# Cross-attention on one core: scores of both sequences side by side, and one projection of keys ahead of two of the transposes of probabilities

### What is the reference?

```python
q = (layernorm(x) @ w_q)            # 32 x 128 x 1024, 16 heads of 64
k, v = ctx @ w_k, ctx @ w_v
attn = softmax(q @ k.T / 8)         # per head, 128 x 128
x = x + (attn @ v) @ w_o
```

### What was edited?

In PE's program, scores of tile 1 follow those of tile 0 at once, and scores of tile 3 those of tile 2. The projection k2 now stands ahead of the transposes of tile 0, and k0 ahead of those of tile 2; k3 and k1 stay behind them. The list `mid`, which sets the ring's banks, follows. The programs of the other engines are not touched.

```diff
         mid = ["trA3", "trB3", "q2", "q3", "AV3", "wo0",
-               "trA0", "trB0", "k2", "k3", "AV0", "wo1", "xT", "v01", "v11",
+               "k2", "trA0", "trB0", "k3", "AV0", "wo1", "xT", "v01", "v11",
                "cT", "trA1", "trB1", "q0", "q1", "AV1",
-               "trA2", "trB2", "k0", "k1", "AV2", "v00", "v10"]
+               "k0", "trA2", "trB2", "k1", "AV2", "v00", "v10"]
...
                 if it.cur:
                     scores(it, 0)
+                    scores(it, 1)
                 if it.prev:
                     turn_rows(it, 3)
...
                 if it.cur:
-                    scores(it, 1)
+                    project_T(it, "k", 2)
                     turn_rows(it, 0)
-                    project_T(it, "k", 2)
                     project_T(it, "k", 3)
                     attend(it, 0)
...
                 if it.cur:
                     scores(it, 2)
+                    scores(it, 3)
                     turn_rows(it, 1)
...
                 if it.cur:
                     attend(it, 1)
-                    scores(it, 3)
-                if it.cur:
-                    turn_rows(it, 2)
                 if it.nxt:
                     pe.wait_ge(cT_done, it.b + 2)
                     project_T(it, "k", 0)
+                if it.cur:
+                    turn_rows(it, 2)
                 if it.nxt:
                     project_T(it, "k", 1)
```

### Where does the old version spend its time?

One profiled execution on the slowest core, in us unless ns is written; L12 is line 12 of the kernel. 1 busy time (PEld: TensorE's weight loads), 2 busy tenths in 40 slices (PEclk: granted clock), 3 DMA queues, 4 the chain that ended last, 5 costly groups with the idle time before them and its releaser, 6 DMA issues. The chain is left out here.

```text
span 1620.1 us, 39879 instructions
## 1 busy us (share of the span) xinstructions
PE 1529.3 (94%) x12472; PEld 1406.8 (87%) x12473; DVE 1140.3 (70%) x2730; ACT 932.5 (58%) x2277; POOL 825.5 (51%) x766
## 2 busy tenths in 40 slices
PE   6899999999999999799999999999899779999994
PEld 5799999999999999789999899988799758888884
DVE  6788887878888886477777777778877674333553
ACT  4577777777777777444444444444366566645442
POOL 4488888878888887322222222222156574622221
PEclk9799999999999999789999999999999899999998
DMA  4221112111111121120000000000011423322453
GB/s 151 99 63 46 46 46 57 57 46 46 46 46 46 46 59 64 33 85 8 7 6 6 6 13 6 6 7 8 8 41 47 155 90 92 117 70 78 149 160 128
DMA packets 67431, 92.73 MB, mean 57 GB/s; under 512 B 7579, under 2 KB 56095, under 8 KB 67361
## 3 DMA queue, kind: packets, MB, share of 16 engines
q1 hardware_dynamic: 57664, 72.55, 15.0%
q0 software_dynamic: 6816, 16.86, 2.9%
q10 hardware_dynamic: 2880, 2.43, 0.4%
HBM read 59.67 MB, written 33.97 MB: 58 GB/s over the span
## 5 line engine op out<-in xcount | busy, mean ns | idle before, releaser
L1897 POOL TENSOR_TENSOR p<-p,rden 128x512 f32<-128x512 f32 x128 | 130.5, 1040 | 345.7 <-DVE rden L1753 345.7
L1241 POOL TENSOR_TENSOR t<-t 128x384 f32<-128x384 f32 x128 | 150.5, 1186 | 42.4 <-DVE t L1029 41.9
L2238 DVE TENSOR_TENSOR hT_lo<-ring,hT_hi 128x512 fp32r<-128x512 f32 x78 | 53.9, 691 | 160.4 <-ACT hT_hi L2154 157.2
L2314 POOL DMA_INDIRECT ys_dram<-y_out,idx_at x78 | 77.8, 997 | 170.2 <-ACT y_out L2166 153.6
L1641 ACT COPY pT<-ring 128x512 f32<-128x512 f32 x128 | 68.9, 590 | 110.1 <-PE ring L1543 109.7
L743 PE MATMUL ring<-wa_lo,xT_hi 128*128 128x384 f32 (+2 forms) x320 | 126.4, 395 | 5.5 <-ACT qkT L910 3.1
L775 PEld LDWEIGHTS ring<-v,aT 128*128 128x128 f32 x1024 | 125.0, 194 | 2.8 <-issue 1.6
L775 PE MATMUL ring<-v,aT 128*128 128x65 f32 x1024 | 123.9, 275 | 1.7 <-ACT aT L889 1.1
L1247 POOL TENSOR_TENSOR f_sb<-var_y,pow_half 128x8 f32<-128x8 f32 x64 | 114.9, 1796 | 9.9 <-DVE var_y L1059 9.8
L1631 ACT ACTIVATE p<-p 128x512 f32<-128x512 f32 x128 | 81.1, 634 | 63.2 <-DVE p L1742 62.3
L745 PE MATMUL ring<-wa_hi,xT_hi 128*128 128x384 f32 (+2 forms) x320 | 115.1, 360 | 0.0
(11 more groups left out here) (261 smaller groups left out, 5350.5 us busy)
## 6 DMA issues: line engine op xcount, KB each, us to landing
gate_all<-gate_dram SPq DMA_DIRECT2D x32, 512.0 KB, 4.4
in<-xs_dram SPq DMA_DIRECT2D x78, 129.0 KB, 2.1
xs_dram<-zero_row SPq DMA_DIRECT2D x26, 258.0 KB, 4.4
pair<-ys_dram SPq DMA_DIRECT2D x20, 256.0 KB, 3.0
in<-in_ctx SPq DMA_DIRECT2D x16, 256.0 KB, 2.7
w_raw<-in_w SPq DMA_DIRECT2D x8, 512.0 KB, 5.9
xs_dram<-zero_row SPq DMA_DIRECT2D x26, 129.0 KB, 4.6
raw<-in_w SPq DMA_DIRECT2D x1, 3072.0 KB, 10.9
```

What stands on the lines that cost most here:

```text
L1241: nc.gpsimd.tensor_tensor(t1[j][:], t1[j][:], t2[j][:], ALU.add).then_inc(rope_added, 1)
L1897: nc.gpsimd.tensor_tensor(p_sb[i][:], p_sb[i][:], rden[:, i, :].rearrange("p (h o) -> p h o", o=1).to_broadcast([P, 4, P]), ALU.mult).then ...
```

### What were the times without the change?

| what | value |
|---|---|
| time, median of 3 (lowest, highest) | 1612.69 us (1609.11, 1613.1) |
| profiled execution, time | 1621.88 us |
| profiled execution, span | 1620.1 us |
| PE busy, whole span | 94% |
| DVE, ACT, POOL busy, whole span | 70%, 58%, 51% |
| 900 to 940 us, in the cross-attention: PE, DVE, ACT, POOL busy of 40 us | 40.00, 31.77, 18.84, 11.04 us |
| the same stretch, PE clock granted | 1.00 of full speed |

### Faster or slower?

Slower: a run takes 2.2% more time than it did.

The changed kernel took 1648.35 us (median of 4, 1645.89 to 1653.62) against 1612.89 us before (median of 4, 1609.11 to 1614.36). The ratio is 1.0222 with a 95% interval of 1.0204 to 1.0241: slower by some 35 us. The two profiled executions, at 1621.88 and 1653.62 us, are both longer than their medians, so their spans differ by 31.8 us only.

The account below looks back on a forecast made before the run. PE was taken to bound the cross-attention. Waits of 1.1 and 0.8 to 0.9 us plus 0.1 us for an alternation made 2.1 us a turn, about 32 us in 15 turns: 1643 us, 8 times in 10 between 1624 and 1655.

Parts of the forecast that it names:

- PE would stand before AV0 and AV2 until DVE had read k2 and k0: Cross-attention: AV0 and AV2 need banks of k2 and k0, which DVE reads late; PE waits 1.1 and 0.8 to 0.9 us.
- PE bounds the stage, so every new wait is paid in full: Cross-attention: PE is busy in all of a 40 us stretch at full clock, so any new wait adds fully.
- The sizes of the two waits: Per turn, PE waits 1.1 us before AV0 (there at 3.9, k2 read at 5.0) and 0.8 to 0.9 before AV2.
- Reordering can gain next to nothing inside a turn: PE's program in a cross-attention turn: no matmul is removed, so the new order saves next to nothing.
- one more alternation of f32 and fp32r: PE's program: one more switch between f32 and fp32r matmuls a turn adds some 0.1 us.
- 2.1 us a turn, in 15 turns 32 us: Both waits and the added alternation make 2.1 us a turn, about 32 us in 15 turns; the last turn gains little.
- The way to the other side: Earlier scores let DVE's softmax move forward, key waits vanish, waits in last and sort turns shrink: 1608 us; faster 0.06.

### Why was the prediction right?

The forecast was 1643 us, 1624 to 1655, slower; the kernel took 1648.35 us against 1612.89. Direction and mechanism were right; some terms of the sum were off, and their errors partly offset each other.

The names are those of the diff: k0 to k3 are projections of keys, trA and trB transposes, AV0 to AV3 the products with the values, wo0 and wo1 the output projections. PE multiplies matrices; DVE copies the finished keys out.

**The main cause.** The forecast was that PE would stand before AV0 and AV2 until DVE had read k2 and k0, and so it was. Four PSUM banks are handed out in turn, so the product with the values now has to wait until DVE has read the key bank four places ahead, and DVE reads it only after a softmax step of four instructions. PE waits 1.36 us before AV0 and 0.91 us before AV2 in each turn. With PE's program left exactly as changed and only DVE's two key copies moved ahead of that softmax step, the kernel took 1610.14 us, 0.23% under the kernel before (ratio 0.9964 to 0.9990): without these waits, nothing of the 35 us remains.

**PE bounds the stage, so every new wait is paid in full.** Right. PE was busy in all of 740 to 1100 us before, and in 339.65 us of those 360 after; taking the waits of 2.27 us a turn away made the turn 2.35 us shorter. The Trainium skill ("Perfetto Trace Analysis", section Optimization Strategy) reads the same gap, repeated on the engine that should be saturated, as a possible sign of too little PSUM or SBUF for the next tile. Here the repeated gap is indeed a wait for a bank, but the number of banks was the same before without it; the order of the reads decided, as the run at 1610.14 us shows.

**The sizes of the two waits.** Forecast 1.1 and 0.8 to 0.9 us, measured 1.36 and 0.91. Before AV0 the copy of k2 was ready a little later than forecast (AV0 5.2 us after the end of wo0 instead of 5.0), and PE was there a little sooner.

**"Reordering can gain next to nothing inside a turn", and one more alternation of f32 and fp32r costs 0.1 us.** The first is wrong, the second near. With the waits gone, a turn of the new order takes 36.21 us, 0.48 us less than the 36.69 before. Scores alone take 1.09 us and two sets in a row 1.99 us, which saves 0.4 us a turn. Where wo0 now runs straight into k2, wo0, the transposes of tile 0, k2 and k3 together take some 0.14 us less. Around tile 2, where the alternation is added, k0, transposes and k1 take 3.89 us instead of 3.83: it costs 0.06 us. Net, an ordinary turn got 1.87 us longer and not 2.1.

**"2.1 us a turn, in 15 turns 32 us."** That the total came close is partly luck. At the 1.87 us measured, 15 turns would give 28 us; the rest came from a term that the sum didn't have, since all turns were taken as alike. (32 us on 1612.69 would also be 1645 and not 1643; the prediction gives no reason for the difference.) In the turns in which DVE also sorts, the key copy stands behind the sort too, and AV0 waited 5.75 and 3.63 us. After the first of these the granted clock was 0.50 for about 6 us. The last four turns before the closing one cost 8.4 us beyond the ordinary 1.87 us each. Ten ordinary turns (18.7 us), these four (15.9) and 0.6 us in the closing turn make 35.2 us, the measured 35. The Trainium skill ("TensorE: Matmul & The Clock Gate", section HAM oscillation — how this bites in real kernels) describes waits that make PE's clock fall, with the work after them run at half rate; the trace agrees: the product with the values took 1.97 us after the long wait and 1.09 us elsewhere.

**The way to the other side.** It was that earlier scores let DVE pull its softmax forward, so that keys are read in time, and that waits in the late turns shrink. The first did not happen: in DVE's program the addition of wo0 stands ahead of the softmax of tile 1, and the low half of AV1 ahead of that of tile 3, and each of them needs a result of PE first. DVE's maxima of tile 1 began at 928.34 us, 1.8 us after the end of wo0 (1.7 before the change), though the scores had been ready since about 918.7 us. Of the second a little came true: the wait of 5.37 us in the turns of the sort became 3.69, but the two new ones of 5.75 and 3.63 us outweigh it.

**Neither half of the change would do it alone.** With only the scores side by side the kernel took 1623.24 us (ratio 1.0054), with only the keys ahead of the transposes 1628.36 us (1.0080). Left where they were, the scores fill 1.1 us between wo0 or AV1 and the key, and with them PE arrives just before DVE has read it: in the ordinary turns some 0.1 us of wait is left before each of AV0 and AV2, and most of that run's cost lay in the turns of the sort. With the scores moved and the keys not, a turn cost 0.64 us more: the transposes waited about 1 us for POOL, which gives them their input, less the 0.4 us that adjoining scores save. With k0 alone put back into its old place the changed kernel took 1635.63 us, and its turn became 0.92 us shorter, as large as the wait before AV2.

### What carries over to other kernels?

Where buffers rotate in a fixed order, moving a job also changes which earlier job each later one waits for. Write out, for every job behind the moved one, whose reader now frees its buffer and what stands ahead of that read in the reader's program. If it comes late, move the read and not the job: here two copies moved on DVE turned 2.2% slower into 0.2% faster. And price the odd turns, in which the reader has extra work, apart from the ordinary ones.

### What did the runs show of the hardware?

Two sets of 16 score matmuls, which work on 64 rows of the array at a time, take 1.99 us in a row and 2 x 1.09 us when apart. The runs don't show what the 0.2 us is: entering and leaving this form, or something else at its edge. It is worth 0.4 us in a turn of 36.69 us.

A PE wait of 5.75 us was followed by about 6 us at a granted clock of 0.50, while waits of 1.36 and 0.91 us in every turn left it at 1.00 (740 to 1100 us). Shorter ones than 5.75 us were enough elsewhere: a wait of 2.91 us, with the keys copied first, and one of 2.37 us, with only the keys moved, were each followed by about 3 us at or near 0.50, the former only after about 1 us of work at 1.00.

PE's idle times in the profile come out a little short, as they count from modelled ends. With only the keys moved, AV0 began 0.31 us after the matmul before it instead of 0.20, held by DVE's key copy, and the list of waits shows nothing; distances between starts do.
